# TensorE's loop turned round: a tile's transposes first, its products behind them, no peeled first tile

## The diff under test

In TensorE's loop the choice among the copies of the transposes comes first and the products stand behind it, both for the same tile. The transposes of tile 0 ahead of the loop go, and so does the guard of the last copy. The other engines' programs are the same.

```diff
             pe.wait_ge(ident_ready, 1)
-            turn(0, 0)
             with pe.Fori(0, groups) as g:
                 with pe.Fori(0, per_group) as b:
                     with pe.If(g * per_group + b < tiles // QUARTET):
                         with pe.Fori(0, QUARTET) as s:
-                            products(g * SLOTS + b * QUARTET + s)
 
                             for hi in range(per_group):
                                 with pe.If(b == hi):
                                     for lo in range(QUARTET):
-                                        u = hi * QUARTET + lo + 1
                                         with pe.If(s == lo):
-                                            if lo < QUARTET - 1:
-                                                turn(g, u)
-                                            else:
-                                                with pe.If(g * per_group + b < tiles // QUARTET - 1):
-                                                    turn(g + u // SLOTS, u % SLOTS)
+                                            turn(g, hi * QUARTET + lo)
+                            products(g * SLOTS + b * QUARTET + s)
```

## What the kernel has to compute

```python
def reference(sparse, dense):              # (16384, 26*128) f32, (16384, 128) f32
    emb = sparse.reshape(B, 26, 128)
    gram = jnp.einsum('bfd,bgd->bfg', emb, emb)
    interactions = gram[:, _IU, _JU]       # the 325 pairs above the diagonal
    return jnp.concatenate([sparse, interactions, dense], axis=1)   # (16384, 3781) f32
```

## Where the time went without the edit

| | |
|---|---|
| time, median of 3 runs | 1168.32 us (1167.98 to 1168.53) |
| time of the profiled execution | 1167.95 us |
| its span | 1166.4 us |
| PE, PEld busy | 763.7 us (65%), 723.1 us (62%) |
| DVE, ACT, POOL busy | 31%, 29%, 43% |
| DMA | 466.44 MB, mean 400 GB/s; queue q1 94.9% of 16 engines |
| instruction fetches (q14) | 53 packets, 0.43 MB |
| chain that ended last | DMA 55%, PE 16%, SP's queue 14%, issue 5% |

### Its profile

How to read it: one execution, slowest core, us unless ns; L and a number is a source line. 1 busy time by engine, 2 the same in 40 slices (tenths; PEclk the granted TensorE clock), 3 DMA queues, 4 the chain that set the end, 5 groups by cost and what they waited for, 6 DMA issues and landing times.

```text
span 1166.4 us, 81616 instructions
## 1 busy us (share of the span) xinstructions
PE 763.7 (65%) x36096; PEld 723.1 (62%) x36096; DVE 366.6 (31%) x513; ACT 343.6 (29%) x641; POOL 498.8 (43%) x3334
## 2 busy tenths in 40 slices
PE   4477777667666676666666766766666666666670
PEld 4466676656665666566656666666666666665660
DVE  1133333333323332323232333323333233323330
ACT  2133333323322332233223322322233223322330
POOL 1255555444444444444444434444454344444441
PEclk8799999998999989999999999989999899999996
DMA  9989999999999999999999999999999999999953
GB/s 388 419 334 409 415 420 418 425 425 422 422 419 422 425 420 424 423 424 420 423 420 412 410 401 408 404 402 410 413 405 397 410 401 412 402 405 402 405 230 148
DMA packets 41018, 466.44 MB, mean 400 GB/s; under 512 B 6144, under 2 KB 6144, under 8 KB 8192
## 3 DMA queue, kind: packets, MB, share of 16 engines
q1 hardware_dynamic: 36864, 457.52, 94.9%
q0 software_dynamic: 4096, 8.40, 2.0%
HBM read 226.49 MB, written 247.79 MB: 407 GB/s over the span
## 4 chain that ended last, share of the span: by engine, by line
DMA 55%; PE 16%; SPq 14%; issue 5%; POOL 4%; ACT 2%; DVE 1%; POOLq 0%; DVEq 0%
DMA row_buf<-sparse_dram 55%; SPq L108 11%; PE turned_ps L141 9%; PE gram_ps L154 7%; POOL row_buf L243 4%; SPq L104 3%; ACT emb_t L216 2%; DVE gram_rows L191 1%; POOL out_dram L245 0%; SPq L107 0%; POOLq L245 0%; POOLq L240 0%; POOLq L53 0%; SPq L103 0%; DVEq L189 0%
## 5 line engine op out<-in xcount | busy, mean ns | idle before, releaser
L243 POOL COPY row_buf<-gram_rows 128x25 f32<-128x25 f32 (+24 forms) x3200 | 438.9, 194 | 641.8 <-DVE gram_rows L191 641.8
L141 PE MATMUL turned_ps<-ident,row_buf 128*128 128x128 f32 x3328 | 456.2, 302 | 221.4 <-DMA row_buf<-sparse_dram 196.4
L216 ACT COPY emb_t<-turned_ps 128x384 f32<-128x384 f32 (+1 forms) x640 | 342.3, 552 | 791.9 <-PE turned_ps L141 782.8
L141 PEld LDWEIGHTS turned_ps<-ident,row_buf 128*128 128x128 f32 x3328 | 425.9, 157 | 234.2 <-issue 234.2
L154 PEld LDWEIGHTS gram_ps<-emb_t 128*32 128x32 f32 x32768 | 297.3, 109 | 182.0 <-issue 181.8
L154 PE MATMUL gram_ps<-emb_t 128*32 128x25 f32 x32768 | 307.5, 192 | 154.2 <-ACT emb_t L216 134.8
L185 DVE COPY emb_t<-turned_ps 128x384 f32<-128x384 f32 (+1 forms) x384 | 235.7, 635 | 331.1 <-PE turned_ps L141 319.2
L191 DVE STREAM_TRANSPOSE gram_rows<-gram_ps 128x800 f32<-128x800 f32 x128 | 130.2, 1017 | 441.2 <-PE gram_ps L154 441.2
L245 POOL DMA_DIRECT2D out_dram<-dense_dram x128 | 67.2, 525 | 2.0 <-issue 2.0
L216 ACT ACT_TABLE_LOAD x1 | 1.3, 1283 | 1.1 <-PEq L262 1.1
L202 DVE MEMSET emb_t<- 128x768 f32 x1 | 0.7, 698 | 1.5 <-PEq L262 1.5
## 6 DMA issues: line engine op xcount, KB each, us to landing
out_dram<-row_buf SPq DMA_DIRECT2D x128, 1826.5 KB, 45.5
row_buf<-sparse_dram SPq DMA_DIRECT2D x128, 1664.0 KB, 45.6
out_dram<-dense_dram POOLq DMA_DIRECT2D x128, 64.0 KB
```

Of the source, the lines that this page charges most:

```text
L141: last = nc.tensor.transpose(at, row_buf[:, u, f * D:(f + 1) * D], ident[:, :])
L216: nc.scalar.copy(dst, src).then_inc(gathered[c % TBANKS], 1)
L243: last = nc.gpsimd.tensor_copy(row_buf[:, u, at:at + NL - f], gram_rows[u % 2][:, f, f + 1:NF])
```

## Measured

The kernel needs nearly the same time, 0.43% more.

| | before | after |
|---|---|---|
| time, median of 6 runs | 1167.89 us (1166.11 to 1168.53) | 1172.81 us (1171.85 to 1173.58) |
| ratio, 95% interval | | 1.0043 [1.0033, 1.0053] |
| span of the profiled execution | 1166.4 us | 1171.8 us |

The account below looks back on a forecast made before the run. The kernel was taken as DMA-bound nearly everywhere, but with its start bound through TensorE: 7 us later there, less 2 us for the missing copy and perhaps 2 us for earlier code, sum +3 us, 1171.3 us, 8 in 10 within 1166.0 to 1176.0.

Parts of the forecast that it names:

- code arrives in its order in memory, and the first products wait for all twelve copies: At the start, all twelve copies lie ahead of the products, so the first products wait for all of them to arrive.
- the second transposes and products then have nothing to hide behind, 7 us later, and 4 us come back, so +3 us at the start: At the start, 1.1 + 4.7 + 1.1 us come unhidden; the missing copy returns 2 us, code arriving beside the first load perhaps 2.
- what the thirteenth copy gives back: At the start, the missing copy returns about a thirteenth of both holes and the work between, 24 / 13 = 2 us.
- a delay of tiles 1 to 5 goes into the time one for one: At the start, loads need stores and those need TensorE, so such a delay lengthens the kernel about one for one.
- later the jump back is covered by the waits for loads: In later tiles, the loop's jump back comes ahead of the transposes, where waits for loads cover it; no time added.
- The strongest way to the other side: At the start, the 13.42 us hole is jumps over unarrived bodies; dropping the peeled copy saves some 3 us, 1165 us; faster 0.13.

## Review

### Why the prediction had the right direction and the wrong reason

**The main cause.** The kernel is slower because TensorE's own time per tile rose from 7.53 to 8.13 us (tiles 6 to 24) in the first thirty tiles or so, in which it works on tiles that landed up to about 60 us earlier. Of the 0.60 us the gaps make 0.42: the gap between the products of one tile and the transposes of the next grew from 1.01 to 1.61 us, and the one behind the transposes shrank from 1.07 to 0.89. The loop's jump back and the choice among the twelve copies now stand together in the first gap, while before a part of them lay behind the transposes, where TensorE waits for ScalarE's last copy in any case. TensorE therefore caught up with the loads at tile 30 instead of 24. As long as it lags, one of the 16 DMA engines needs 9.85 us for a tile instead of 8.97, and a tile counts as loaded when that engine is done: 6 tiles x 0.88 = 5.3 us, where 4.9 were measured (1167.89 to 1172.81 us). In the two profiles the last engine was 0.9 us ahead at tile 12, took 5.9 us more from tile 12 to tile 36, and 0.5 us more for all the rest.

That time on TensorE costs there and not later is shown by two runs. With 12 extra transposes per tile in half of the first 36 tiles of the kernel before, and its code order kept, the time rose to 1173.76 us, ratio 1.0052. The same extra work in tiles 54 to 83 left the time of its own tiles as it was (376.3 against 376.4 us from tile 48 to 90); that kernel's ratio of 1.0019 lay, in its profile, in the early tiles and the start, where its two conditions run too. With three quarters of the products left out in the first 36 tiles the changed kernel took 1154.35 us, 13 us less than the kernel before: the same direction, but more than the shorter time per tile accounts for. Weaker doses did not move the time as a count of tiles foretold. With 8 extra transposes in half of all tiles, the kernel before took 1169.03 us, ratio 1.0001, though its profile lost 3.1 us from tile 12 to 36; with as many transposes fewer the changed kernel took 1171.67 us and did not return to the time before, though its profile gained 4.4 us there; and with 8 extra the changed kernel caught up 7 tiles later still and lost nothing from tile 12 to 36.

**Step: code arrives in its order in memory, and the first products wait for all twelve copies.** Right, as far as the trace shows: the holes ahead of and in the first products are 5.12, 4.58 and 4.84 us, and each ends after a block of code has arrived.

**Step: the second transposes and products then have nothing to hide behind, 7 us later, and 4 us come back, so +3 us at the start.** This step failed: the start lost nothing. The second products ended 2 us earlier (42.0 against 44.0 us), TensorE began tile 6 at 74.7 us in both kernels, and the load of tile 12 landed 0.9 us earlier. The term mis-sized is what the thirteenth copy gives back. It was put at 2 us, its share of the holes, but code came in blocks of 16 KB, each about 6 us after the one before while the DMA was 96% busy: by the order of blocks and holes the second products needed four before, the last starting at 36.8 us, and three after, the last at 28.7. By this spacing one block less is worth about 6 us there, not 2; other effects at the start were not ruled out.

**Step: a delay of tiles 1 to 5 goes into the time one for one.** Not tested by the change, which had no such delay. With 8 extra transposes in each tile of slots 1 to 5 of the kernel before the load of tile 12 landed 1.5 us later and the last load 1.4 us later in the profile; the timed runs gave a ratio of 1.0029, 3 us, with gains and losses after tile 12 in between. It may hold roughly; the size stays open.

**Step: later the jump back is covered by the waits for loads.** Wrong for the first thirty tiles, and right after them (0.5 us from tile 36 to the end). This is the step on which the outcome turned: a term put at nothing was worth 5.9 us from tile 12 to 36. The trace before already showed it: 102 waits for loads in 128 tiles leave 25 tiles without one, and the chain of waits ran through TensorE to 171 us. That stretch was read as the start alone, because the DMA moved 419 GB/s in it and looked full. It was full with the engines that ran ahead, while the time went by the last one.

**The number.** The forecast was 1171.3 us, +3 us, and 1172.81 us were measured. That they lie so near is luck: the +3 us were to come from the start, which lost nothing, and the loss came from the later tiles, where none was expected.

**The strongest way to the other side**, that dropping the peeled copy shortens the start by 3 us, was half right: the start did get shorter, by 0.9 us at tile 12, and more than that was lost later.

What stays open is what slows that DMA engine while TensorE lags. In that time SyncE's issues take 0.3 to 0.7 us each, after it mostly 2 to 7 us, and in the kernel before 15 of 1063 store packets from 120 to 195 us take over 0.8 us, up to 1.1 instead of 0.55, and none of 1443 from 300 to 400 us; that these hang together was not tried. Nor is the level the same in all kernels: it was 9.85 us per tile before and after the change, but 9.63 to 9.65 with much extra work on TensorE and 9.17 with products left out, so a count of tiles times 0.88 us fits this change and not every experiment.

### What to carry to other kernels

A loop that is turned round keeps its instructions and their order, and still moves the branch time from one gap to another: put it in the gap where the engine waits for someone else anyway. Look for stretches in which an engine works off a backlog; there its own time per tile can count even if its waits elsewhere are long and the DMA is busy. For a DMA-bound kernel read the sixteen landing times of a load, for bytes per second and busy share are means that hide the one engine that the semaphore waits for.

### What the runs showed of the hardware

One of the 16 DMA engines was slower than the rest in all nine kernels, about 8.97 us per tile where the middle one needs (245.7 - 90.1) / 18 = 8.64 from tile 12 to 30, and a second one lies between (tile 90: 769.7, 783.9 and 800.5 us for the last three of the kernel before). Its lag grows to about 34 us, and from there on the others go no further ahead of it and the DMA's mean falls from about 421 to about 405 GB/s; that it is the 12 slots that hold them back is likely and was not tried. The Trainium skill, "DMA: Bandwidth & Descriptors", section "Latency and other measured facts", says that two of the 16 engines, 7 and 15, are usually slower and suspects, without certainty, the descriptor rings of GpSimd's DMAs; two late ones agree with the traces, which don't tell the engine's number. GpSimd issues the copies of the dense columns in this kernel; it was not tried without them.

The landing counts agree with what the same page says in "Why a DMA increments its semaphore by 16 and not by 1": the engines finish independently, and only the sixteenth increment means that all data is there.
